# Perceiver layer: the key mask as a 97th row of the stacked score operands, in place of a one-row product per score tile

## The chip, the cores and the metric

The kernel runs on one core of one Trainium2 chip. The metric is the device time of one execution in microseconds (us), as a median of three runs. Beside it stands one profiled execution, with the start and length of every instruction on every engine; all rows shown here are from that one.

The engines are called as the profile calls them: PE is TensorE (matmuls), PEld its weight loads, DVE is VectorE, ACT is ScalarE, POOL is GpSimd, SP is SyncE, which only issues DMAs here. POOL issues DMAs too.

## The reference, cut to what matters

Two layers follow each other: a cross-attention layer with 16 heads of 128, and a Perceiver layer with 16 heads of 32, whose keys are the context (masked) and the latents (not masked). The change touches only the second.

```python
# batch 8, 256 latents, 256 context tokens, D = 512; NH = 16 heads of DH = 32
h = concatenate([ctx, latents], axis=1)                       # 512 keys per batch element
q = (latents @ q_w + q_b).reshape(b, 256, NH, DH)
kv = (h @ kv_w + kv_b).reshape(b, 512, NH, DH, 2)
attn = einsum('bkhd,bnhd->bhkn', q, kv[..., 0]) / DH
full_mask = concatenate([mask.astype(bool), ones((b, 256), bool)], axis=-1)
attn = softmax(where(full_mask[:, None, None, :], attn, -inf))
attn_out = einsum('bhkn,bnhd->bkhd', attn, kv[..., 1]).reshape(b, 256, 512) @ out_w + out_b + latents
out = gelu(rmsnorm(attn_out) @ mlp_w1 + mlp_b1) @ mlp_w2 + mlp_b2 + latents
```

## The kernel before

The batch is worked off in two halves of four elements (1024 tokens). Each half runs the first layer's attention, its MLP, the Perceiver layer (segment "l1") and the second MLP. All products are in fp32r; where more precision is wanted, an operand is split into a high part (written by ACT, rounded) and a low part (the rest, written by DVE or POOL), and three products hi*hi, hi*lo, lo*hi are summed.

**The Perceiver segment.** A half has 8 units (two groups of 8 heads times 4 batch elements); a unit has 8 heads. `L1_PLAN` lists the jobs of all engines in one order, and every engine follows it. At head h of a unit ("step h") PE runs:

- `s`: the scores of the head two ahead, into one of two score buffers in PSUM (2 x [128, 512]);
- two `t` jobs: eight 128x128 transposes of the probabilities of head h;
- a `c` job: the context product of head h-1 (eight matmuls);
- and at some steps one more: `v` twice at step 0 (values), `o` at steps 4 and 5 (output product of the unit before), `q` at steps 2 and 6 and `k` at steps 3 and 7 (queries and keys of four heads of the next unit).

All jobs but `s` write to a ring of four PSUM banks in job order, so a job waits until DVE has read the job four places ahead of it (`ring_free`). In this order the `k` of step 3 or 7 takes the bank that the `q` of the step before had, and the first `v` of step 0 takes the bank of the `k` of step 7.

For each head DVE takes the maximum of the scores (`nmax`, L952), ACT the exponential and row sums (`exps`, L686), DVE the reciprocal (`recip`, L958), POOL the scaling of the probabilities (`norm`, L489), PE the transposes, ACT and DVE the high and low part of the transposed tile (L674, L919), PE the context, ACT and DVE its sum (L674, L1268). For `q` and `k` ACT writes four high parts (L860) and DVE four low parts (L1243), one for each head.

**The score product.** The scores of a head need q*k with three terms, and a head has only 32 columns. So the three terms are stacked on the partitions: `lq` holds hi, lo, hi in rows 0 to 31, 32 to 63, 64 to 95, and `lk` holds hi, hi, lo. ACT and DVE write the first and the low part; POOL copies the repeated high parts with two DMAs for each group of four heads (L607, L608; semaphore `stack_done`). One matmul with 96 rows then gives all three terms. The mask is added by a second matmul of one row: a row of ones in partition 96 times `maskrow` (0 or -1e30 for the 256 context keys), accumulated on top. `maskrow` is made once per half by DVE (`mask_row`, L1219) from the mask that POOL loaded (L560).

**Memory.** All big operands of a segment share one tile, `arena` (13,568 columns). `h1`, the MLP's hidden layer, lay in columns 0 to 4095 and 6160 to 10255 of it, `lq` and `lk` in columns 5120 to 11263.

## Time and profile before

| what | value |
|---|---|
| median of three runs | 3541.81 us (3541.14 to 3543.07) |
| the profiled execution | 3545.18 us, its span 3543.3 us |
| mean granted TensorE clock in it | 0.987 |
| busy: PE, PEld, DVE, ACT, POOL | 96%, 83%, 58%, 48%, 38% |
| DMA | 161.59 MB, mean 46 GB/s |

The span runs from the first to the last instruction; the profiled execution's own time lies 1.9 us above its span. The two Perceiver segments are the stretches from about 1205 to 1584 us and from about 2967 to 3342 us. A busy PE is not a PE at its peak: matmuls are pipelined, and the time from one start to the next tells more than a duration. In a timeline, "[0.53 <-PE scores L1573]" says that the engine sat idle for 0.53 us before the instruction, and what ended the wait. PEclk is the granted clock as a share of 2.4 GHz.

### The profile page before, as it was taken

The numbers are of one execution on the slowest core, as the hardware profiler recorded it, in microseconds if no ns is written. First come the engines' busy times: TensorE is split into PE (matmuls) and PEld (weight loads), VectorE is DVE, ScalarE is ACT, GpSimd is POOL, SyncE is SP. The second block draws the span as 40 slices with busy tenths as digits, with TensorE's granted clock in tenths as the row PEclk, the third lists the DMA queues.
The fourth block names the chain that finished last, engine by engine and source line by source line (L and its number), as shares of the span: only waits on it lengthen the run. The fifth ranks groups of instructions, "written<-read, shape, count | busy, mean of one in ns | idle before, by whom it ended". The sixth has DMA issues, their size and how long they took to land.

```text
span 3543.3 us, 56011 instructions
## 1 busy us (share of the span) xinstructions
PE 3418.6 (96%) x19904; PEld 2936.0 (83%) x19904; DVE 2055.3 (58%) x3568; ACT 1706.7 (48%) x3681; POOL 1362.8 (38%) x1454
## 2 busy tenths in 40 slices
PE   7999999999999999989999999999999999999899
PEld 6888888888878778777878888888888787877777
DVE  5555566555562478874265555665555625788732
ACT  4444444444443477773344444444444435677632
POOL 5333344434342344353153434344343423444421
PEclk9999999999999999999999999999999999999999
DMA  3111111101112211012220101111111112011121
GB/s 112 43 43 37 39 42 32 52 27 51 30 40 63 69 28 40 22 34 84 74 78 27 53 27 45 35 37 48 33 48 33 42 54 78 19 40 25 43 60 39
DMA packets 65823, 161.59 MB, mean 46 GB/s; under 512 B 21456, under 2 KB 21456, under 8 KB 64656
## 3 DMA queue, kind: packets, MB, share of 16 engines
q1 hardware_dynamic: 59136, 135.77, 12.7%
q0 software_dynamic: 6544, 23.91, 2.7%
q8 instruction: 89, 1.46, 0.2%
q14 instruction: 54, 0.44, 0.0%
HBM read 138.68 MB, written 8.39 MB: 42 GB/s over the span
## 4 chain that ended last, share of the span: by engine, by line
PE 83%; DVE 10%; ACT 3%; POOL 3%; issue 2%; DMA 0%; ACTq 0%; SPq 0%; DVEq 0%; POOLq 0%
PE ring L1319 68%; PE ring L1339 6%; PE scores L1319 4%; PE ring L1590 3%; DVE arena L1243 3%; DVE nms L954 2%; DVE nm L952 2%; PE scores L1571 1%; PE scores L1573 1%; POOL hT_lo L473 1%; ACT probs L686 1%; POOL probs L489 1%; DVE res L948 1%; POOL arena L473 1%; DVE arena L919 1%
## 5 line engine op out<-in xcount | busy, mean ns | idle before, releaser
L1319 PE MATMUL ring<-w_hi,arena 128*128 128x512 f32 x2176 | 739.3, 399 | 29.0 <-POOL arena L615 13.6
L456 POOL TENSOR_TENSOR w_lo<-w_raw,w_hi 128x1024 fp32r<-128x1024 f32 (+1 forms) x224 | 507.6, 2269 | 357.9 <-ACT w_hi L664 357.9
L489 POOL TENSOR_SCALAR probs<-probs,rc 128x256 f32<-128x256 f32 (+1 forms) x768 | 411.0, 550 | 405.6 <-DVE rc L958 405.3
L473 POOL TENSOR_TENSOR arena<-tmp,arena 128x512 fp32r<-128x512 f32 x160 | 210.6, 1316 | 900.8 <-ACT arena L681 900.8
L686 ACT ACTIVATE probs<-scores,nms 128x257 f32<-128x257 f32 (+1 forms) x768 | 411.4, 541 | 257.4 <-DVE nms L954 252.2
L1319 PEld LDWEIGHTS ring<-w_hi,arena 128*128 128x128 f32 x2176 | 413.4, 190 | 119.5 <-issue 16.6
L1319 PE MATMUL ring<-hT_hi,w_hi 128*128 128x512 f32 (+1 forms) x1280 | 474.3, 371 | 7.2 <-POOL w_lo L456 3.7
L1319 PE MATMUL ring<-hT_lo,w_hi 128*128 128x512 f32 (+1 forms) x1280 | 471.5, 368 | 0.0
L1319 PE MATMUL ring<-hT_hi,w_lo 128*128 128x512 f32 (+1 forms) x1280 | 471.4, 368 | 0.0
L1319 PE MATMUL ring<-w_lo,arena 128*128 128x512 f32 x1088 | 430.8, 396 | 0.0
L948 DVE TENSOR_TENSOR res<-ring,res 128x512 f32<-128x512 f32 x416 | 285.1, 686 | 234.1 <-PE ring L1319 227.1
L921 DVE SCALAR_TENSOR_TENSOR arena<-ring,pa,arena 128x512 fp32r<-128x512 f32 x256 | 192.0, 750 | 371.2 <-ACT arena L676 371.0
L676 ACT ACTIVATE arena<-ring,pa 128x512 fp32r<-128x512 f32 x256 | 176.2, 689 | 414.2 <-PE ring L1319 414.2
L1339 PE MATMUL ring<-ident,probs 128*128 128x128 f32 x2352 | 324.0, 282 | 27.3 <-DVE arena L921 9.3
L952 DVE TENSOR_REDUCE nm<-scores 128x2 f32<-128x514 f32 (+1 forms) x384 | 331.0, 862 | 31.8 <-PE scores L1573 23.2
L1319 PE MATMUL ring<-w_hi,cT_hi 128*128 128x256 f32 x1152 | 333.8, 290 | 8.7 <-DVE arena L1243 8.5
L919 DVE TENSOR_TENSOR arena<-ring,arena 128x512 fp32r<-128x512 f32 x512 | 328.7, 681 | 8.3 <-ACT arena L674 8.2
L1319 PE MATMUL ring<-w_lo,cT_hi 128*128 128x256 f32 x1152 | 326.6, 284 | 0.0
L1319 PE MATMUL ring<-w_hi,cT_lo 128*128 128x256 f32 x1152 | 326.6, 284 | 0.0
L1339 PEld LDWEIGHTS ring<-ident,probs 128*128 128x128 f32 x2352 | 268.5, 144 | 62.6 <-POOL probs L489 15.6
L664 ACT ACTIVATE w_hi<-w_raw 128x1024 fp32r<-128x1024 f32 x208 | 216.6, 1048 | 212.7 <-PE ring L1319 212.7
L681 ACT ACTIVATE arena<-tmp 128x512 fp32r<-128x512 f32 x160 | 101.4, 634 | 412.5 <-DVE tmp L932 412.5
(95 smaller groups left out, 6545.0 us busy)
## 6 DMA issues: line engine op xcount, KB each, us to landing
w_raw<-wsets SPq DMA_DIRECT2D x208, 512.0 KB, 3.6
vr_raw<-vrows SPq DMA_DIRECT2D x52, 256.0 KB, 3.9
arena<-arena POOLq DMA_DIRECT2D x32, 256.0 KB, 3.1
res<-x SPq DMA_DIRECT2D x16, 256.0 KB, 3.9
latents<-res POOLq DMA_DIRECT2D x4, 1024.0 KB, 4.8
arena<-arena POOLq DMA_DIRECT2D x32, 128.0 KB, 2.2
res<-latents POOLq DMA_DIRECT2D x4, 1024.0 KB, 7.0
out<-res SPq DMA_DIRECT2D x16, 256.0 KB, 2.0
```

The source lines that it names most:

```text
L456: ins = g.tensor_tensor(W[1][:, lo:lo + width], w_raw[:, lo:lo + width], f32(W[0][:, lo:lo + width]), ALU.subtract)
L473: g.tensor_tensor(dst_lo, src, f32(dst_hi), ALU.subtract).then_inc(tmp_done, 1)
L489: ins = g.tensor_scalar(dst[:, q, :], dst[:, q, :], rc[:, j, q:q + 1], 1.0, ALU.mult, ALU.mult)
L664: a_.activation(W[0][:, c], w_raw[:, c], ACT.Copy).then_inc(w_hi[grp], 1)
L676: ins = a_.activation(dst, src, ACT.Identity, bias=bias)
L686: ins = a_.activation(dst[:, q, :], S[sp][:, q, 0:width], ACT.Exp, bias=nms[:, j, q:q + 1], scale=scale, accum_out=rsum[:, j, q:q + 1])
L919: ins = v_.tensor_tensor(dst_lo, src, f32(dst_hi), ALU.subtract)
L921: ins = v_.scalar_tensor_tensor(out=dst_lo, in0=src, scalar=bias, in1=f32(dst_hi), op0=ALU.add, op1=ALU.subtract)
L948: v_.tensor_tensor(res[:, tile, :], ring[s.bank(e)][:, :], res[:, tile, :], ALU.add).then_inc(ring_free, 1)
L952: v_.tensor_reduce(nm[:, j, :], S[sp][:, :, 0:width], AX.X, ALU.max).then_inc(nm_done, 1)
L1319: ins = t_.matmul(dst, lhs[a], rhs[b], start=(k == 0), stop=(k == n - 1))
L1339: ins = t_.transpose(bank[:, c * P:(c + 1) * P], src, ident[:, :])
```

## The change

The one-row product is dropped. `lq` and `lk` get a 97th row (partition 96): ones in `lq`, the mask and zeros in `lk`. One matmul of 97 rows then gives the masked scores. Row 96 of `lq` and the zeros of `lk` (the latent keys) are set by POOL's memsets twice in each half, since the first layer overwrites them; `h1` and the stacks are moved so that the MLP leaves most of that row alone. DVE now makes the mask row in place in `probs`; POOL copies it by DMA to partition 100 of `arena` at the start of the segment, and for every group of four heads a third DMA writes the unit's 256 mask values four times into row 96 of `lk`.

```diff
-        ones = sb("ones", [P, P], F32R)
...
-        h1, _ = take(halves(AW), 0, (4, TOK))
+        h1, _ = take(halves(4 * TOK), 0, (4, TOK))
...
-        lq, at = take([arena], 2 * LW, (2, 4, SEQ))
-        lk, at = take([arena], at, (2, 4, KEYS1))
-        lq, lk = lq[0], lk[0]
+        lv = arena[:, 2 * LW:2 * LW + 4 * VW].rearrange("p (t n) -> p t n", n=VW)
+        LQK, MLP_END = 2 * LW + 4 * VW, 2 * 4 * TOK
+        starts = [LQK + 4 * SEQ, LQK + 8 * SEQ, LQK, LQK + 8 * SEQ + 4 * KEYS1]
+        lq = [arena[:, a:a + 4 * SEQ].rearrange("p (f n) -> p f n", f=4) for a in starts[0::2]]
+        lk = [arena[:, a:a + 4 * KEYS1].rearrange("p (f n) -> p f n", f=4) for a in starts[1::2]]
         QH, QL, QH2 = KH, KH2, KL = [slice(i * DH1, (i + 1) * DH1) for i in range(3)]
-        STACK = slice(0, 3 * DH1)
-        maskrow = arena[MASK_AT:MASK_AT + 1, 2 * LW:2 * LW + HB * SEQ]
+        STACK = slice(0, MASK_AT + 1)
+        INIT = 4
+        mask_raw = probs[MASK_AT:MASK_AT + 1, 0:HB * SEQ]
+        mask_row = arena[MASK_AT + 4:MASK_AT + 5, MLP_END:MLP_END + HB * SEQ]
...
-            g.memset(f32(ones[:, :]), 1.0).then_inc(const_done, 1)
...
# POOL, mlp_in of the first MLP
-                    pool.dma_start(probs[MASK_AT:MASK_AT + 1, 0:HB * SEQ].bitcast(I32), mask[s.h]).then_inc(mask_ld, 16)
+                    pool.dma_start(mask_raw.bitcast(I32), mask[s.h]).then_inc(mask_ld, 16)
+                    pool.wait_ge(w_lo[WK], s.n + 2)
+                    g.memset(f32(arena[MASK_AT:MASK_AT + 1, MLP_END:LQK + 8 * SEQ]), 1.0).then_inc(init_done, 1)
+                    for i in range(2):
+                        g.memset(f32(lk[i][MASK_AT:MASK_AT + 1, :, SEQ:]), 0.0).then_inc(init_done, 1)
+                    pool.wait_ge(init_done, INIT * s.h + 3)
...
# POOL, l1: ahead of the plan, then at each k
+                pool.wait_ge(ring_full, s.src.job(("G", 1, 3)) + 1)
+                pool.wait_ge(mask_done, s.h + 1)
+                alone(pool)
+                pool.dma_start(f32(mask_row), mask_raw).then_inc(mask_st, 16)
+                pool.wait_ge(w_lo[WV], s.n + 1)
+                g.memset(f32(arena[MASK_AT:MASK_AT + 1, LQK:MLP_END]), 1.0).then_inc(init_done, 1)
+                pool.wait_ge(init_done, INIT * (s.h + 1))
+                pool.wait_ge(mask_st, 16 * (s.h + 1))
+                alone(pool)
...
-                        pool.dma_start(f32(lq[QH2, i, :, :]), f32(lq[QH, i, :, :])).then_inc(stack_done, 16)
-                        pool.dma_start(f32(lk[KH2, i, :, :]), f32(lk[KH, i, :, :])).then_inc(stack_done, 16)
+                        b = u % HB
+                        pool.dma_start(f32(lq[i][QH2, :, :]), f32(lq[i][QH, :, :])).then_inc(stack_done, 16)
+                        pool.dma_start(f32(lk[i][KH2, :, :]), f32(lk[i][KH, :, :])).then_inc(stack_done, 16)
+                        pool.dma_start(f32(lk[i][MASK_AT:MASK_AT + 1, :, 0:SEQ]),
+                                       f32(mask_row[:, b * SEQ:(b + 1) * SEQ]).unsqueeze(1).broadcast_to([1, 4, SEQ])
+                                       ).then_inc(stack_done, 16)
...
# DVE
-                v_.tensor_scalar(maskrow, probs[MASK_AT:MASK_AT + 1, 0:HB * SEQ].bitcast(I32), 0, MASKED,
-                                 ALU.is_equal, ALU.mult).then_inc(mask_done, 1)
+                v_.tensor_scalar(mask_raw, mask_raw.bitcast(I32), 0, MASKED, ALU.is_equal, ALU.mult).then_inc(mask_done, 1)
...
-            v_.memset(f32(arena[:, 2 * AW:]), 0.0)
+            v_.memset(f32(lv[:, :, G1 * 64:]), 0.0)
...
# PE
-                            pe.wait_ge(stack_done, 32 * (s.h * 2 * UNITS + 2 * u + i // 4 + 1))
+                            pe.wait_ge(stack_done, 48 * (s.h * 2 * UNITS + 2 * u + i // 4 + 1))
                         if head == 0:
-                            pe.wait_ge(mask_done, s.h + 1)
+                            pe.wait_ge(init_done, INIT * (s.h + 1))
                         pe.wait_ge(exp_done, s.score(head) + 1)
                         for q in range(2):
-                            dst = S[head % 2][:, q, :]
-                            t_.matmul(dst, lq[STACK, i // 4, i % 4, q * P:(q + 1) * P], lk[STACK, i // 4, i % 4, :],
-                                      start=True, stop=False)
-                            ins = t_.matmul(dst[:, 0:SEQ], ones[MASK_AT:MASK_AT + 1, :], maskrow[:, b * SEQ:(b + 1) * SEQ],
-                                            start=False, stop=True)
+                            ins = t_.matmul(S[head % 2][:, q, :], lq[i // 4][STACK, i % 4, q * P:(q + 1) * P],
+                                            lk[i // 4][STACK, i % 4, :], start=True, stop=True)
                         ins.then_inc(s_full, 1)
```

The rest of the diff renames the indices of `lq` and `lk` in ACT's and DVE's writes of the parts (`dst[hi, i, f, :]` becomes `dst[hi, f, :]`), and takes one from the count of `const_done`, since `ones` is gone.

## Rows read from the trace of the kernel before

**Rows 1.** The page, parts 1 and 4: busy engines, and the chain by line.

```profile
PE 3418.6 (96%) x19904; PEld 2936.0 (83%) x19904; DVE 2055.3 (58%) x3568; ACT 1706.7 (48%) x3681; POOL 1362.8 (38%) x1454
...
PE ring L1319 68%; PE ring L1339 6%; PE scores L1319 4%; PE ring L1590 3%; DVE arena L1243 3%; DVE nms L954 2%; DVE nm L952 2%; PE scores L1571 1%; PE scores L1573 1%; POOL hT_lo L473 1%; ACT probs L686 1%; POOL probs L489 1%; DVE res L948 1%; POOL arena L473 1%; DVE arena L919 1%
```

**Rows 2.** Busy time by stretch: start:end, length, each engine, PEclk, DMA.

```profile
core 0: us, PE busy (x) PEld busy (x) DVE busy (x) ACT busy (x) POOL busy (x), PEclk, DMA share, GB/s
1217.00:1252.00 35.00, 31.62 (x161) 25.07 (x160) 25.17 (x44) 25.11 (x53) 16.95 (x20) 0.80 0.07 15
1252.00:1300.40 48.40, 45.26 (x280) 37.96 (x280) 36.33 (x67) 33.89 (x77) 23.04 (x31) 0.89 0.12 31
1346.17:1391.97 45.80, 43.92 (x292) 36.62 (x292) 37.03 (x69) 36.62 (x81) 21.92 (x29) 1.00 0.16 42
2978.67:3009.70 31.03, 27.34 (x160) 21.64 (x160) 24.98 (x45) 25.07 (x53) 16.95 (x20) 0.95 0.09 17
```

**Rows 3.** Line 1573, the one-row product: count, ns min/median/max.

```profile
L1573 PE MATMUL scores<-arena,ones x256: 377/378/578, 1217.4 to 3330.4; 1*128 1x256 f32 x128
```

**Rows 4.** PE's timeline in unit 2, one head: start, us, line, tiles.

```profile
1352.33 0.40 PE L1319 MATMUL ring<-w_hi,arena 128*128 128x512 f32 x1
1352.57 0.40 PE L1571 MATMUL scores<-arena 96*128 96x512 f32 x1
...
1353.21 0.50 PE L1571 MATMUL scores<-arena 96*128 96x512 f32 x1
1353.64 0.38 PE L1573 MATMUL scores<-arena,ones 1*128 1x256 f32 x1
1353.95 1.09 PE L1339 MATMUL ring<-ident,probs 128*128 128x128 f32 x8
...
1355.83 0.28 PE L1319 MATMUL ring<-hT_hi,w_hi 128*128 128x256 f32 x1
```

**Rows 5.** The chain over one unit: shares by line, then start, us.

```profile
by line: PE ring L1319 34.9%; DVE arena L1243 13.1%; PE ring L1590 13.0%; PE ring L1339 11.3%; PE scores L1571 5.8%; PE scores L1573 5.4%; DVE nm L952 5.4%; ACT arena L860 3.0%; POOL probs L489 3.0%; POOL arena L473 2.8%; DVE tmp L932 1.5%;
...
1346.17 1.24 DVE nm L952
...
1367.37 6.02 PE ring L1319 x48
...
1376.17 1.21 PE ring L1590 x8
...
1391.18 0.76 DVE arena L1243
```

**Rows 6.** DVE's timeline in unit 2, the two waits of a stretch.

```profile
1354.06 1.23 DVE L952 TENSOR_REDUCE nm<-scores 128x2 f32<-128x1024 f32 x1 [0.53 <-PE scores L1573]
...
1357.94 1.97 DVE L1243 SCALAR_TENSOR_TENSOR arena<-ring,pa,arena 32x256 fp32r<-32x256 f32 x4 [0.76 <-ACT arena L860]
```

**Rows 7.** POOL's timeline: before a segment, at its start, in unit 2.

```profile
1069.09 0.73 POOL L455 TENSOR_TENSOR vrow<-vr_raw 128x256 f32<-128x256 f32 x1 [3.81 <-ACT w_hi L664]
...
1213.29 0.53 POOL L607 DMA_DIRECT2D arena<-arena  x1 [5.81 <-ACT arena L860]
...
1346.33 0.52 POOL L608 DMA_DIRECT2D arena<-arena  x1
1347.88 1.35 POOL L489 TENSOR_SCALAR probs<-probs,rc 128x512 f32<-128x512 f32 x2 [1.04 <-DVE rc L958]
...
1376.64 1.36 POOL L489 TENSOR_SCALAR probs<-probs,rc 128x512 f32<-128x512 f32 x2 [0.53 <-DVE rc L958]
```

**Rows 8.** DMA issues: count, KB each, median us from issue to landing.

```profile
arena<-arena POOLq DMA_DIRECT2D x32, 256.0 KB, 3.1
...
probs<-mask POOLq DMA_DIRECT2D x2, 4.0 KB, 3.6
```

**Rows 9.** POOL's memset of the ones, 128 columns.

```profile
L434 POOL MEMSET ones<- x1: 204/204/204, 0.9 to 0.9; 128x128 f32 x1
```

**Rows 10.** PE's timeline in unit 0, a head at the lower clock.

```profile
1255.15 1.97 PE L1339 MATMUL ring<-ident,probs 128*128 128x128 f32 x8 [0.90 <-POOL probs L489]
```

More of the change, by code:

```diff
@@ L280, in build @@
         assert at <= LW and 2 * AW <= arena.shape[1]
-        lq, at = take([arena], 2 * LW, (2, 4, SEQ))
-        lk, at = take([arena], at, (2, 4, KEYS1))
-        lq, lk = lq[0], lk[0]
+        lv = arena[:, 2 * LW:2 * LW + 4 * VW].rearrange("p (t n) -> p t n", n=VW)
[3 more added lines that the diff above has]
+        lk = [arena[:, a:a + 4 * KEYS1].rearrange("p (f n) -> p f n", f=4) for a in starts[1::2]]
         QH, QL, QH2 = KH, KH2, KL = [slice(i * DH1, (i + 1) * DH1) for i in range(3)]
-        STACK = slice(0, 3 * DH1)
-        maskrow = arena[MASK_AT:MASK_AT + 1, 2 * LW:2 * LW + HB * SEQ]
-        lv = arena[:, at:at + 4 * VW].rearrange("p (t n) -> p t n", n=VW)
+        STACK = slice(0, MASK_AT + 1)
+        INIT = 4
+        mask_raw = probs[MASK_AT:MASK_AT + 1, 0:HB * SEQ]
+        mask_row = arena[MASK_AT + 4:MASK_AT + 5, MLP_END:MLP_END + HB * SEQ]
         wq, wk, wv = (take(W, 1024 * i, (KD, FEAT))[0] for i in range(3))
@@ L324, in build @@
         part_hi = sem("part_hi")
-        stack_done = sem("stack_done")
+        stack_done, init_done, mask_st = sem("stack_done"), sem("init_done"), sem("mask_st")
         row_done = sem("row_done")
@@ L856, in l1 @@
                         act.wait_ge(ring_full, s.job(e) + 1)
-                        dst, hi, width = (lq, QH, SEQ) if kind == "q" else (lk, KH, KEYS1)
+                        dst, hi, width = (lq[i], QH, SEQ) if kind == "q" else (lk[i], KH, KEYS1)
                         for f in range(4):
                             r, col = slice(f * DH1, (f + 1) * DH1), "qk".index(kind) * G1 + 4 * i + f
-                            ins = a_.activation(dst[hi, i, f, :], bank[r, 0:width], ACT.Identity, bias=pa[r, col:col + 1])
+                            ins = a_.activation(dst[hi, f, :], bank[r, 0:width], ACT.Identity, bias=pa[r, col:col + 1])
                             if f < 3:
@@ L891, in l1 @@
                         hi_of_tmp(s, None, e, hT[0][:, i, pair(0)], tmp[:, s.slot(e), :])
-            act.wait_ge(const_done, 3)
+            act.wait_ge(const_done, 2)
             a_.activation(credit[:, 2:3], ident[:, 0:1], ACT.Copy).then_inc(exp_done, 2)
@@ L1215, in mlp_in, with mask_bias @@
                         add_out(s, None, e, p * TP + k)
-            def mask_row(s):
+            def mask_bias(s):
                 dve.wait_ge(mask_ld, 16 * (s.h + 1))
-                v_.tensor_scalar(maskrow, probs[MASK_AT:MASK_AT + 1, 0:HB * SEQ].bitcast(I32), 0, MASKED,
-                                 ALU.is_equal, ALU.mult).then_inc(mask_done, 1)
+                v_.tensor_scalar(mask_raw, mask_raw.bitcast(I32), 0, MASKED, ALU.is_equal, ALU.mult).then_inc(mask_done, 1)
             def l1(s):
@@ L1238, in l1 @@
                         parts = 3 * (s.h * len(L1_QK) + L1_QK.index(e))
-                        dst, lo, hi, width = (lq, QL, QH, SEQ) if kind == "q" else (lk, KL, KH, KEYS1)
+                        dst, lo, hi, width = (lq[i], QL, QH, SEQ) if kind == "q" else (lk[i], KL, KH, KEYS1)
                         for f in range(4):
@@ L1242, in l1 @@
                             dve.wait_ge(*((part_hi, parts + f + 1) if f < 3 else (hi_done, s.job(e) + 1)))
-                            ins = v_.scalar_tensor_tensor(out=dst[lo, i, f, :], in0=bank[r, 0:width],
-                                                          scalar=pa[hi, col:col + 1], in1=f32(dst[hi, i, f, :]),
+                            ins = v_.scalar_tensor_tensor(out=dst[lo, f, :], in0=bank[r, 0:width],
+                                                          scalar=pa[hi, col:col + 1], in1=f32(dst[hi, f, :]),
                                                           op0=ALU.add, op1=ALU.subtract)
@@ L1279, in l1 @@
                         stage_ln_tile(s, e)
-            v_.memset(f32(arena[:, 2 * AW:]), 0.0)
+            v_.memset(f32(lv[:, :, G1 * 64:]), 0.0)
             v_.memset(credit[:, 3:4], 0.0).then_inc(ring_free, 4)
-            dve.wait_ge(const_done, 3)
+            dve.wait_ge(const_done, 2)
             def do(s, i):
@@ L1297, in do @@
                     if s.kind == "mlp_l1":
-                        mask_row(s)
+                        mask_bias(s)
                     mlp(s, i)
@@ L1606, in l1 @@
                         from_xn(s, e)
-            pe.wait_ge(const_done, 3)
+            pe.wait_ge(const_done, 2)
             def do(s, i):
```

## The prediction

> **What bounds the kernel now.** I read the page first: PE is busy 96% of the span, no other engine over 83% (PEld, the loads beside PE's own matmuls), and the chain of work that ended last is mostly PE, with 4% and 1% and 1% of it in `scores` [rows 1]. This chain shows only that PE matters over the whole run. What the change is worth has to be read from the two Perceiver segments, so I went on to the busy time by stretch. From unit 1 on a unit takes 45.8 us; PE is busy 43.9 us of it, DVE 37.0, ACT 36.6, at a clock of 1.00 (2.4 GHz) [rows 2]. DVE and ACT are thus only about 9 us per unit behind PE. That is the number to keep in mind: whatever PE gains beyond it meets two other engines.
>
> Next, PE's timeline for one head. The pair of score products and their one-row products begin at 1352.57 and the transposes at 1353.95: 1.38 us. An ordinary matmul of 512 columns starts 0.24 us before the next (1352.33 to 1352.57) [rows 4]. So of the 1.38 us only 0.48 is score work; the rest is the one-row product and the changes between 96 rows and one row around it (0.43 us from the second score product to its one-row product).
>
> Last, the chain inside one unit, from one end of DVE's `k` parts (1346.17) to the next (1391.94). PE's score lines hold 5.8% + 5.4% of it, 5.1 us, which is four pairs of eight [rows 5]. The other four pairs are run while the chain is elsewhere: in DVE's and ACT's `k` parts, and in the path from `v` over DVE, ACT and POOL to the context product at 1376.17.
>
> **The change part by part.**
>
> *Removed:* 256 one-row products [rows 3], two for each of 128 heads. The new 97-row product is in no row. Low bound: two matmuls at the ordinary pitch, 0.48 us per head. High bound: each still takes the 0.43 us seen behind the second score product, 0.86. I take 0.48, since the 96-row product at 1352.57 follows a 128-row one at just that pitch [rows 4] and no row change is left. PE's work falls by 1.38 - 0.48 = 0.90 us per head, 115 us in all; by the high bound 0.52 and 67.
>
> *What a steady unit gets of it.* On the chain stand four pairs: 4 x 0.90 = 3.6 us per unit. Two limits take part of that back.
> - From 1346.17 to `q`'s parts at 1357.94 the chain holds two pairs, 1.8 us. But in these 11.8 us DVE waits only 0.53 and 0.76 us [rows 6]; the rest is its own work, so this part can shrink by 1.3 at most. I take 1.1, since PE's way to `q` still goes through POOL's scaling of 1.36 us [rows 7]. Then `v` (6.02 us [rows 5]) follows as now.
> - From the context product at 1376.17 to 1391.94 stand the other two pairs, 1.8. PE would come to the transposes at about 1376.17 + 1.21 + 0.48 = 1377.9 less some overlap, but POOL's scaling of that head lasts to 1376.64 + 1.36 = 1378.0 [rows 5, 7]: 0.2 to 0.4 is lost. Then `k` needs `q`'s bank: PE comes to it 0.48 + 1.88 us (transposes and context, 1353.95 to 1355.83 [rows 4]) behind `q`, while DVE's `q` parts take 1.97 us [rows 6] behind ACT's first: about 0.4 lost. I take 1.0 of 1.8.
>
> Together 2.1 us per unit, so 1.5 of 3.6 are given back; it is between 0.6 (four pairs at 0.52, less the same 1.5) and 3.6. Five whole units of each half run like this one: 10 x 2.1 = 21.
>
> *The start of a segment.* With the same instructions (161 and 160 on PE) the first stretch takes 35.0 us at clock 0.80 in the first half and 31.0 at 0.95 in the second [rows 2]. In the first half the fall to 1.2 GHz comes straight behind two heads' score and one-row products, the first at 1217.4 [rows 3]. Without one-row products I expect it not to come: 4.0 us (bounds 0 and 4.0). Besides, some pairs lie on the chain: 1.4 in each half (0 to 4.5, five pairs). From 1252.0 to 1300.4 the clock is 0.89 and the unit 2.6 us longer than a steady one [rows 2]; I take 4.0 for each half, the 2.1 of a steady unit and 1.9 since at half the clock a pair's cut is larger (bounds 2 and 5.5). The last unit has no `q`, `k`, `v` of a next one beside it: 1.7 for each half (1.1 to 3.6). Sum: 4.0 + 2 x (1.4 + 4.0 + 1.7) = 18.2.
>
> *Added on POOL's queue.* Behind it wait the scaling of every head and the low parts.
> - The third copy: issue 0.53, as the one at 1346.33 (0.52); POOL is then free at 1347.4 and its next work starts at 1347.88 [rows 7], so nothing waits. It lands 3.6 us after its issue, by the mask's load of 4 KB [rows 8], at 1346.85 + 3.6 = 1350.5, and the scores of that group are at 1352.57: 2.1 us of cover. DVE sets both times, so the cover stays. Were it gone, PE's score product would wait, and with it all that follows on PE, 1 us per unit for each us.
> - At the first group of a segment the scores start with the first stretch, at about 1217.0 [rows 2], and the second copy lands at 1213.8 + 3.1 = 1216.9 [rows 7, 8]; the third is issued at 1214.35 and lands at 1217.5 to 1218: 0.5 to 1 us late, once per half. I take 1.0 in all.
> - The copy of the mask and the memset at the start: by POOL's memset of 128 columns in 0.204 us [rows 9] the 768 columns cost 0.2 to 1.2, the copy 0.53 and 3.6 to landing; POOL idles 5.81 us there before the first `k` copy [rows 7]. Hidden.
> - The memsets in the first MLP, 3,328 columns: 0.6 to 5.3 us; POOL idles 3.81 us before the split of `WV` that stands behind them [rows 7], which the next weight set needs, not this one: 0; with that cover gone 1.5 in each half.
>
> *The rest* (layout, `mask_bias`, smaller memset on DVE, no `ones`) removes work that nothing waits for: 0.
>
> *The clock.* Less work on PE with the same waits means more pauses on it. In unit 0, behind a wait of 0.90 us, PE runs at 1.2 GHz: eight transposes took 1.97 us [rows 10] instead of 1.09 [rows 4]. In a steady unit PE waits 45.8 - 43.9 = 1.9 us in all, and the clock is 1.00 [rows 2]. I expect waits up to about 1.7 us (ahead of `v` and ahead of the first context product) between full stretches, and take no price. The Trainium skill, "TensorE: Matmul & The Clock Gate", section "A second HAM failure mode: psum-queue depth-cycling", tells of a kernel that cycles through PSUM banks and whose short pauses between groups of matmuls make the clock swing and cost throughput; this ring of four banks is of that kind. Unit 0's row agrees, the steady units' do not. By that rule the sum is that of the slower rival below.
>
> **Sum.** 21 + 18.2 - 1.0 = 38.2. The profiled execution's 3545.2 becomes 3507.0. Its time lies 3.4 above the median of the runs, 3541.8, so I forecast 3504.
>
> **The rivals.** A change under 0.2%, 7.1 us, can't be told from none.
> - *The forecast:* part of the gain, the rest given back to DVE and the bank ring. 3475 (all bounds of the gain, 10 x 3.6 + 4.0 + 2 x 13.6 = 67 us) to 3525. Chance 0.70.
> - *PE stays the bound:* all 115 us, 3427. For it: PE waits 1.9 us per unit now. Against: DVE's 37.0 us and the four pairs off the chain. Chance 0.10, most of it for a part of the way, near 3460.
> - *Slower, by the clock:* each unit falls to 1.2 GHz as unit 0 does. One such spell per unit costs about 48.4 - 45.8 = 2.6 us, over 14 units 36 us: 3540, no change. Two (ahead of `v` and behind it) cost 73: 3577. It decides from about one spell per unit. For it: unit 0. Against: in steady units the full stretches (`k`, `v`, `q`, `o`) stay. Chance of two or more 0.09, of about one 0.06.
> - *The edit cuts less than it should:* the 97-row product costs 0.86 per pair; the sum falls to about 22 us, 3520. It lies in the forecast. With DVE as the bound at once and under 7 us left: 0.02. What remains, 0.03, are gains from 7 to 17 us.
>
> So faster 0.70 + 0.10 + 0.03 = 0.83, same 0.08, slower 0.09. The range 3470 to 3535 takes in the forecast, the small gains and the nearer part of the second case.
>
> **What would show it.** No one-row products; a pair of score products in about 0.5 us; a steady unit of about 43.7 us at clock 1.00; DVE's share of the chain up, its waits on PE's scores gone, PE's waits on DVE (`ring_free`) up; the third copy landing before its scores except at a segment's first group. Wrong if: the steady unit is under 42.2 us or over 45.2, the clock leaves 1.00 in steady units, or PE waits for a copy in each unit.

## The result, and the profile after

The changed kernel takes 3505.38 us (median of four runs, 3504.48 to 3511.43) against 3541.47 (3539.91 to 3543.07): a ratio of 0.9902, 95% interval 0.9885 to 0.9919, or 36.1 us less. The forecast was 3504. The profiled execution is the slowest of the four: 3511.43 us, span 3509.6, mean granted clock 0.987, where the other three have 0.990 and 0.991.

The page's parts 1 and 4 of the changed kernel stand against [rows 1].

```profile
PE 3309.2 (94%) x19648; PEld 2888.8 (82%) x19648; DVE 2068.0 (59%) x3568; ACT 1707.3 (49%) x3681; POOL 1390.1 (40%) x1495
...
PE ring L1336 68%; PE ring L1356 5%; PE scores L1336 4%; DVE arena L1260 4%; ACT probs L704 2%; DVE nms L972 2%; DVE nm L970 2%; PE ring L1604 1%; ACT arena L878 1%; DVE arena L937 1%; POOL hT_lo L473 1%; POOL probs L489 1%; DVE res L1018 1%; DVE res L966 1%; DVE tmp L961 1%
```

256 matmuls are gone, PE's busy time fell by 109 us, and the Perceiver's score line (L1571 and L1573 before, L1587 now) has left the list of the chain. The span fell by a third of what PE lost. Where the rest went is read from the stretches, in the columns of [rows 2]: the first stretch of each half (from the first scores to the end of `k`), the second of each half, a steady unit of each half.

```profile
1217.20:1246.50 29.30, 22.03 (x146) 19.38 (x146) 24.98 (x44) 24.62 (x53) 17.36 (x21) 0.88 0.08 17
2960.60:2990.35 29.75, 22.24 (x146) 19.64 (x146) 25.30 (x44) 24.59 (x53) 17.34 (x21) 0.89 0.08 16
1246.50:1290.10 43.60, 35.88 (x264) 33.11 (x264) 36.72 (x67) 33.70 (x77) 24.20 (x33) 0.96 0.13 36
2990.35:3035.55 45.20, 37.52 (x264) 34.78 (x264) 36.73 (x66) 33.80 (x77) 24.23 (x33) 0.92 0.14 35
1377.31:1420.93 43.62, 37.20 (x276) 33.87 (x276) 37.52 (x69) 33.70 (x77) 21.29 (x30) 1.00 0.15 37
3079.10:3124.35 45.25, 38.73 (x276) 35.42 (x276) 37.79 (x68) 36.73 (x81) 23.09 (x31) 0.96 0.16 42
```

The steady unit fell from 45.8 to 43.6 us, and in it PE (37.2 us) is now no busier than DVE (37.5). The last row is another matter: a steady unit of the second half, 1.6 us longer at a clock of 0.96, the only one of the ten that looks so; more of it below.

Next the score product itself, and PE's waits in one steady unit: all the waits that the timeline has in 1377 to 1421 us. Seven stand there; one pair of score products is shown with them, and the rows left out (...) hold no wait.

```profile
L1587 PE MATMUL scores<-arena x256: 388/394/797, 1217.2 to 3296.8; 97*128 97x512 f32 x128
```

```profile
1377.46 0.47 PE L1336 MATMUL ring<-w_hi,arena 128*128 128x512 f32 x1 [1.65 <-DVE arena L1260]
1380.46 1.09 PE L1356 MATMUL ring<-ident,probs 128*128 128x128 f32 x8 [0.91 <-DVE gel L1285]
...
1383.74 0.63 PE L1587 MATMUL scores<-arena 97*128 97x512 f32 x2
1384.22 1.09 PE L1356 MATMUL ring<-ident,probs 128*128 128x128 f32 x8
...
1390.24 0.39 PE L1336 MATMUL ring<-cT_hi,w_hi 128*128 128x256 f32 x1 [0.27 <-DVE arena L1260]
...
1397.31 0.36 PE L1336 MATMUL ring<-w_hi,cT_hi 128*128 128x256 f32 x1 [1.65 <-DVE arena L1260]
...
1406.08 1.21 PE L1604 MATMUL ring<-arena 128*128 128x256 f32 x8 [1.45 <-POOL arena L473]
1407.98 1.09 PE L1356 MATMUL ring<-ident,probs 128*128 128x128 f32 x8 [0.22 <-POOL probs L489]
...
1414.01 0.38 PE L1336 MATMUL ring<-cT_hi,w_hi 128*128 128x256 f32 x1 [0.27 <-DVE arena L1260]
```

The pair takes 0.48 us from its start to that of the transposes (1383.74 to 1384.22), where it took 1.38 [rows 4]. Eight pairs make 7.2 us of PE's time per unit. The waits add up to 1.65 + 0.91 + 0.27 + 1.65 + 1.45 + 0.22 + 0.27 = 6.4 us. A steady unit before had three of them, on the same producers; here is PE's timeline of the kernel before, in 3104 to 3150 us (its second half):

```profile
3104.03 0.47 PE L1319 MATMUL ring<-w_hi,arena 128*128 128x512 f32 x1 [0.68 <-DVE arena L1243]
3125.09 0.39 PE L1319 MATMUL ring<-w_hi,cT_hi 128*128 128x256 f32 x1 [0.59 <-DVE arena L1243]
3133.91 1.22 PE L1590 MATMUL ring<-arena 128*128 128x256 f32 x8 [0.50 <-POOL arena L473]
```

That is 1.8 us. So of the 7.2 us that PE lost, 2.2 shorten the unit and 4.6 have become waits (6.4 - 1.8); 0.4 is left over in the overlaps. Three old waits grew by 1.0 us each, and four are new: both `k` for the bank that DVE's `q` parts (L1260) hold, and transposes for POOL's scaling (L489), twice. For the first of these transposes, at 1380.46, the profile names DVE's context sum (L1285). But L1285 ends at 1380.47, just after they began, and in the job order the bank that it frees goes to the next context product. By the kernel's waits the transposes need the scaled probabilities, and POOL has those ready at 1379.05 + 1.36 = 1380.41:

```profile
1379.05 1.36 POOL L489 TENSOR_SCALAR probs<-probs,rc 128x512 f32<-128x512 f32 x2 [0.50 <-DVE rc L976]
```

From DVE's maximum to these transposes it takes 3.12 us (1377.34 to 1380.46), as it did before (1346.17 [rows 5] to 1349.29); there PE came just in time, here it waits 0.91.

The chain over the same unit says which work now sets its length, against [rows 5].

```profile
by line: PE ring L1336 37.9%; DVE arena L1260 24.3%; PE ring L1356 7.1%; PE ring L1604 6.6%; ACT arena L878 5.3%; ACT probs L704 3.3%; POOL probs L489 3.2%; DVE nm L970 2.8%; DVE arena L937 2.7%; issue 2.4%; DVE tmp L950 1.6%; ACT arena L69
...
1377.34 1.24 DVE nm L970
...
1383.91 0.47 PE scores L1587 x2
...
1390.24 3.15 PE ring L1336 x24
...
1397.31 5.99 PE ring L1336 x48
...
1406.56 1.38 POOL probs L489 x2
...
1410.03 1.43 PE ring L1336 x12
...
1414.01 3.15 PE ring L1336 x24
```

One pair of score products is left on it, 0.47 us, where four stood, with 5.1; DVE's `q` and `k` parts went from 13% to 24%. Cut at the ends of PE's jobs, the chain lost 0.87 us from the maximum to the end of `q` (11.23 to 10.36), 0.43 from there to the end of `k`, nothing from `k` to `v`, 0.50 from `v` to the second `q` and 0.42 from there to the second `k`: 2.2.

Last POOL's queue, as in [rows 7], and the new DMAs, as in [rows 8].

```profile
1207.41 0.53 POOL L596 DMA_DIRECT2D arena<-probs  x1
1207.98 0.73 POOL L598 MEMSET arena<- 1x768 f32 x1
...
1214.27 0.53 POOL L624 DMA_DIRECT2D arena<-arena  x1
...
1334.32 0.52 POOL L624 DMA_DIRECT2D arena<-arena  x1
1335.34 1.37 POOL L489 TENSOR_SCALAR probs<-probs,rc 128x512 f32<-128x512 f32 x2 [0.51 <-DVE rc L976]
```

```profile
arena<-arena POOLq DMA_DIRECT2D x32, 4.0 KB, 2.8
...
arena<-probs POOLq DMA_DIRECT2D x2, 4.0 KB, 3.1
```

The third copy lands 2.8 us after its issue. In a unit that is 1334.32 + 2.8 = 1337.1, 2.9 us ahead of the first scores that need it, at 1340.04, and POOL still waits 0.51 us for DVE behind the issue: hidden. At the segment's start it is 1214.27 + 2.8 = 1217.1, and the first scores begin at 1217.18 (1217.02 before): 0.2 us.

### The profile page after: what moved, and what is told of

It reads as the page before. It is cut to its first block, busy times and chain, and to the rows that moved or that the text cites. A ratio compares the mean times of both kernels' runs of the same rounds, so it can differ in the third digit from the quotient of the medians.

```text
span 3509.6 us, 55546 instructions
## 1 busy us (share of the span) xinstructions
PE 3309.2 (94%) x19648; PEld 2888.8 (82%) x19648; DVE 2068.0 (59%) x3568; ACT 1707.3 (49%) x3681; POOL 1390.1 (40%) x1495
## 4 chain that ended last, share of the span: by engine, by line
PE 78%; DVE 12%; ACT 5%; POOL 2%; issue 2%; DMA 0%; ACTq 0%; SPq 0%; DVEq 0%; POOLq 0%
PE ring L1336 68%; PE ring L1356 5%; PE scores L1336 4%; DVE arena L1260 4%; ACT probs L704 2%; DVE nms L972 2%; DVE nm L970 2%; PE ring L1604 1%; ACT arena L878 1%; DVE arena L937 1%; POOL hT_lo L473 1%; POOL probs L489 1%; DVE res L1018 1%; DVE res L966 1%; DVE tmp L961 1%
## 5 line engine op out<-in xcount | busy, mean ns | idle before, releaser
L1336 PE MATMUL ring<-w_hi,arena 128*128 128x512 f32 x2176 | 739.4, 399 | 40.6 <-DVE arena L1260 19.8
L489 POOL TENSOR_SCALAR probs<-probs,rc 128x256 f32<-128x256 f32 (+1 forms) x768 | 413.4, 556 | 366.0 <-DVE rc L976 365.7
L1336 PEld LDWEIGHTS ring<-w_hi,arena 128*128 128x128 f32 x2176 | 413.5, 190 | 132.0 <-issue 28.1
```

The source lines that it names most:

```text
L489: ins = g.tensor_scalar(dst[:, q, :], dst[:, q, :], rc[:, j, q:q + 1], 1.0, ALU.mult, ALU.mult)
L1336: ins = t_.matmul(dst, lhs[a], rhs[b], start=(k == 0), stop=(k == n - 1))
```

## The experiments

The kernels of one group ran with the same runs of the kernel before, whose medians were 3542.4 for the first four, 3542.3 for the next four and 3543.9 for the last two. A unit runs from one end of DVE's `k` parts to the next, in the profiled execution.

**The transport alone: the kernel before without the one-row products.**

```diff
-                            t_.matmul(dst, lq[STACK, i // 4, i % 4, q * P:(q + 1) * P], lk[STACK, i // 4, i % 4, :],
-                                      start=True, stop=False)
-                            ins = t_.matmul(dst[:, 0:SEQ], ones[MASK_AT:MASK_AT + 1, :], maskrow[:, b * SEQ:(b + 1) * SEQ],
-                                            start=False, stop=True)
+                            ins = t_.matmul(dst, lq[STACK, i // 4, i % 4, q * P:(q + 1) * P], lk[STACK, i // 4, i % 4, :],
+                                            start=True, stop=True)
```

> The kernel before with its 256 one-row products left out and nothing else changed: the mask is not applied at all, so the scores are unmasked. It has neither the 97th row nor its copies and memsets. Theory (the gain is the one-row products' time on PE, less what DVE and the bank ring give back; the mask's transport is hidden): same as the changed kernel within 4 us, 3501 to 3509, a steady unit of 43.6 us. Rival (the copies, the memsets or their waits take back part of what PE gains): clearly faster than the changed kernel, by 10 us or more, a steady unit of 43.0 or less.

Measured: 3501.64 us (3498.16 to 3510.48), ratio 0.9883, 0.9867 to 0.9900. The interval overlaps that of the changed kernel. Its steady units are 43.56, 43.72, 43.89, 43.89 and 43.53 us in the first half, those of the changed kernel 43.53, 43.71, 43.62, 43.87 and 43.57. Copies, memsets and layout thus cost nothing in a unit; over the whole run the medians are 3.7 us apart, which these intervals don't tell from nothing.

**The switching of rows: both score products, then both one-row products.**

```diff
-                            dst = S[head % 2][:, q, :]
-                            t_.matmul(dst, lq[STACK, i // 4, i % 4, q * P:(q + 1) * P], lk[STACK, i // 4, i % 4, :],
-                                      start=True, stop=False)
-                            ins = t_.matmul(dst[:, 0:SEQ], ones[MASK_AT:MASK_AT + 1, :], maskrow[:, b * SEQ:(b + 1) * SEQ],
-                                            start=False, stop=True)
+                            t_.matmul(S[head % 2][:, q, :], lq[STACK, i // 4, i % 4, q * P:(q + 1) * P],
+                                      lk[STACK, i // 4, i % 4, :], start=True, stop=False)
+                        for q in range(2):
+                            ins = t_.matmul(S[head % 2][:, q, 0:SEQ], ones[MASK_AT:MASK_AT + 1, :],
+                                            maskrow[:, b * SEQ:(b + 1) * SEQ], start=False, stop=True)
```

> The kernel before with the same four products per head in another order: both score products, then both one-row products, so two changes of the number of rows per head in place of four. Theory (what the pair costs is mostly the changes of rows): by the intervals of the trace 0.24 + 0.43 + 0.11 + 0.31 = 1.09 us per head in place of 1.38, a cut of 0.29; four pairs stand on a unit's chain and no limit is reached yet: 1.2 us per unit, a steady unit of 44.6, about 18 us in all, 3523. Rival (the product itself costs the time, whatever stands beside it): no change, 3541. Rival (PE alone sets the time): 128 x 0.29 = 37 us, 3504.

Measured: 3513.05 us (3511.61 to 3515.16), ratio 0.9917, 0.9901 to 0.9934; steady unit 44.3. PE's timeline of one head:

```profile
1342.65 0.63 PE L1570 MATMUL scores<-arena 96*128 96x512 f32 x2
1343.21 0.50 PE L1573 MATMUL scores<-arena,ones 1*128 1x256 f32 x2
1343.64 1.09 PE L1339 MATMUL ring<-ident,probs 128*128 128x128 f32 x8
```

The group takes 0.99 us in place of 1.38, with all its four products still there. So 0.39 of the 0.90 us per head came from the alternating order, and 0.51 from the one-row products with the two changes of rows that are left. The new order also parts each one-row product from the score product whose tile it adds to; that this costs the time, and not the change of rows, is not excluded, but 24 products of `k` that add up in one bank run in 3.15 us, 0.13 each (the chain above). Two thirds of the change's steady gain (1.5 of 2.2 us) can be had by reordering four lines, without a 97th row. The total fell further than expected, since the first stretch (from the first maximum) fell from 32.5 to 27.4 us and the second from 48.4 to 44.5: the granted clock there is 0.89 and 0.96, not 0.80 and 0.89.

**More PE work: the score product twice.**

```diff
-                            ins = t_.matmul(S[head % 2][:, q, :], lq[i // 4][STACK, i % 4, q * P:(q + 1) * P],
-                                            lk[i // 4][STACK, i % 4, :], start=True, stop=True)
+                            for _ in range(2):
+                                ins = t_.matmul(S[head % 2][:, q, :], lq[i // 4][STACK, i % 4, q * P:(q + 1) * P],
+                                                lk[i // 4][STACK, i % 4, :], start=True, stop=True)
```

> The changed kernel with each 97-row score product run twice into the same place (same result), so PE has 0.48 us more per head, without any change of rows. Theory (PE no longer sets the whole unit; 1.5 us per unit of its gain are given back to waits, which can take up work again): 4 x 0.48 = 1.9 per unit on the chain less what the waits hide, so 0.4 to 1.0 us per unit, 8 to 16 us in all, 3513 to 3522. Rival (PE still sets the time): 128 x 0.48 = 61 us, 3567. Rival (PE has no share any more): no change, 3505.

Measured: 3504.88 us (3503.81 to 3507.95), ratio 0.9895, 0.9878 to 0.9911: no slower than the changed kernel, where 8 to 16 us were expected. Windows of a steady unit of each half:

```profile
1335.08:1379.23 44.15, 40.34 (x292) 37.00 (x292) 37.64 (x68) 36.65 (x81) 23.13 (x31) 1.00 0.17 44
3073.71:3117.86 44.15, 40.33 (x292) 37.00 (x292) 37.66 (x68) 36.64 (x81) 23.14 (x31) 1.00 0.17 43
```

Eight pairs more, 3.8 us of PE's work, lengthen an undisturbed unit by 0.45 (43.53 to 43.97 for the first steady unit). The waits of 6.4 us take up most of the rest. In this kernel's own chain four groups of score products stand again, one of them the pair that stood there before. So at the other three PE's path was shorter than the path through the other engines by no more than the doubled pair's 0.47 us. And the second half's unit of 45.2 us and its second stretch of 45.2 are gone (44.15 and 43.0): with more work PE holds its clock there. From the first to the last maximum the first half is 3.5 us longer than in the changed kernel (331.6 to 335.1), the second as long (335.5 and 335.4): there the longer units and the clock cancel. So inside the segments the doubling cost 3.5 us; the two spans, 3506.1 against 3509.6, differ the other way by what lies outside them, and that the medians agree within 0.5 us is partly luck.

**DVE as the limit: the maximum over half the keys, after and before.**

```diff
-            def nmax(b, j, sp, width, scale):
+            def nmax(b, j, sp, width, scale, first=0):
...
-                v_.tensor_reduce(nm[:, j, :], S[sp][:, :, 0:width], AX.X, ALU.max).then_inc(nm_done, 1)
+                v_.tensor_reduce(nm[:, j, :], S[sp][:, :, first:width], AX.X, ALU.max).then_inc(nm_done, 1)
...
-                        nmax(s.score(head), head % 4, head % 2, KEYS1, SCALE1)
+                        nmax(s.score(head), head % 4, head % 2, KEYS1, SCALE1, SEQ)
```

> The changed kernel with DVE's maximum taken over the 256 latent keys only in place of all 512 keys (the shift of the softmax; the probabilities are the same as long as nothing overflows). DVE's reduction falls from 1.23 to about 0.65 us per head, 4.7 us per unit. Theory (DVE takes back what PE gained): a steady unit falls from 43.6 to about 41.5, 32 us in all, 3473 (3460 to 3488). Rival (latencies and the bank ring set the unit, not DVE's amount of work): only the one maximum per unit that stands on the chain counts, 0.6 per unit, 8 us in all, 3497.

> The kernel before with the same short maximum over the 256 latent keys (one-row products kept). Theory (there PE sets the unit, DVE waits for it): only the maxima on the chain count, 5.4% of 45.8 us being two of them per unit: at most 1.2 us per unit, about 14 us in all, 3527 (3522 to 3535). If DVE were the bound before the change as well: as much as in the changed kernel, 32 us, 3510.

Measured: after, 3497.13 us (3493.31 to 3502.20), ratio 0.9870, 0.9854 to 0.9887; before, 3522.66 (3521.38 to 3524.69), ratio 0.9943, 0.9926 to 0.9959. The windows of one steady unit of the changed kernel with the short maximum:

```profile
1333.07:1376.21 43.14, 37.15 (x276) 33.98 (x276) 33.44 (x68) 36.59 (x81) 23.04 (x31) 1.00 0.18 44
```

DVE is 4.3 us less busy, and the unit only 0.55 shorter (43.0 to 43.4 where the clock is 1.00). So the amount of DVE's work is not what holds the unit. Only the one maximum on the chain counts, the 1.24 us at 1377.34, halved; the scaled probabilities come earlier by it, and PE's wait of 0.91 us for them falls to 0.43. In the kernel before, the steady unit lost 0.16 us (45.8 to 45.63), as PE's own work stood right behind. So its total lies in the expected range by luck: the sum had two maxima per unit, but only one opens a unit's chain (the other L952 of the 5.4% opens the next), and it gave little. Its 19 us lie elsewhere. In the first half the second stretch fell from 48.4 to 45.3 and the first, from the first maximum, from 32.5 to 28.1; some 7 us lie outside the segments. The clock is the likely cause: in the windows of these two stretches it is 0.94 and 0.96, against 0.80 and 0.89 [rows 2].

```profile
1216.34:1247.02 30.68, 27.57 (x161) 21.86 (x160) 22.49 (x44) 24.93 (x53) 16.90 (x20) 0.94 0.09 20
1247.02:1292.33 45.31, 42.60 (x280) 35.95 (x280) 33.31 (x67) 33.78 (x77) 22.99 (x31) 0.96 0.12 32
```

**The clock at the start: no one-row products for the first two heads of each half.**

```diff
-                            t_.matmul(dst, lq[STACK, i // 4, i % 4, q * P:(q + 1) * P], lk[STACK, i // 4, i % 4, :],
-                                      start=True, stop=False)
-                            ins = t_.matmul(dst[:, 0:SEQ], ones[MASK_AT:MASK_AT + 1, :], maskrow[:, b * SEQ:(b + 1) * SEQ],
-                                            start=False, stop=True)
+                            plain = head < 2
+                            ins = t_.matmul(dst, lq[STACK, i // 4, i % 4, q * P:(q + 1) * P],
+                                            lk[STACK, i // 4, i % 4, :], start=True, stop=plain)
+                            if not plain:
+                                ins = t_.matmul(dst[:, 0:SEQ], ones[MASK_AT:MASK_AT + 1, :],
+                                                maskrow[:, b * SEQ:(b + 1) * SEQ], start=False, stop=True)
```

> The kernel before without the one-row products of the first two heads of each half only (four products in each; these heads of the first batch element stay unmasked). Theory (in the first half the fall of the clock behind 1217 comes from the run of score and one-row products): the fall does not come, the first stretch (scores of the first head to the end of DVE's k parts at head 3 of unit 0) takes 31 us in place of 35.0 in the first half and 30 to 31 as before in the second, 4 to 5 us in all, 3537. Rival (the fall has another cause): 1 to 2 us in each half at most, the first stretch 33 to 34 us with the fall still there.

Measured: 3535.36 us (3532.74 to 3542.55), ratio 0.9982, 0.9973 to 0.9992: 6 to 7 us for eight products out of 256. Windows of its first two stretches, against [rows 2]:

```profile
1217.50:1248.02 30.52, 26.98 (x156) 21.61 (x156) 24.73 (x44) 24.84 (x53) 16.86 (x20) 0.89 0.09 17
1248.02:1293.75 45.73, 42.50 (x280) 35.85 (x280) 36.11 (x67) 33.75 (x77) 22.97 (x31) 0.96 0.12 33
```

The clock goes from 0.80 to 0.89 and from 0.89 to 0.96, the second stretch from 48.4 to 45.7 us in both halves, and the units behind it stay at 45.8. So the time of the theory came, but not its reason: the fall to 1.2 GHz is still there, only shorter. Four early products in each half are enough to change the clock of the stretches behind them, but they are not needed for the fall or its length: the kernel before with the short maximum keeps them all and has 0.94 and 0.96. What both edits have in common is not shown; both also move the work behind them in time.

**The bank: `k` ahead of the context product.** In the job order `k` then takes another bank than `q`'s, and stands ahead of `c` on every engine; at steps 3 and 7, then at step 3 alone.

```diff
+            if u < UNITS - 1 and h in (3, 7):
+                plan.append(("k", u + 1, h // 4))
             if u or h:
                 plan.append(("c", u, h - 1) if h else ("c", u - 1, G1 - 1))
...
-            if u < UNITS - 1 and h in (2, 3, 6, 7):
+            if u < UNITS - 1 and h in (2, 6):
```

> The changed kernel with k put ahead of the context product c in steps 3 and 7 on every engine, so that k takes the bank that c had in the step before and not that of q, and starts on PE 1 us earlier. Theory (the q to k adjacency in the bank ring gives back part of PE's gain; DVE waits 2.3 us per unit ahead of its q and k parts): 1.0 to 1.5 us per unit less, a steady unit of 42.3, 12 to 20 us in all, 3485 to 3493. Rival (the first v of the next step now waits for c's sum, which DVE does behind k): 0.4 us later per unit there, what is gained at k lost at v, under 0.5 us per unit, 3500 to 3508.

> As the one before, at step 3 only, so that v keeps the bank it has in the changed kernel. Theory: 0.5 to 0.8 us per unit, 7 to 11 us in all, 3494 to 3499; faster than with both steps if v loses more at step 7 than k gains.

Measured: both, 3501.25 us (3497.79 to 3507.81), ratio 0.9890, 0.9873 to 0.9906; step 3 alone, 3496.56 (3495.60 to 3502.94), ratio 0.9876, 0.9860 to 0.9893. The shortest units are 42.7 and 42.8 us, 0.8 less than 43.6, so the place of `k` in the order is on the chain. But others are 44 to 45 us, with spells at 1.2 GHz in them. With both steps the total is the rival's, but not for its reason: the best units gained more than its 0.5. The edit also moves ACT's and DVE's work on `k` ahead of that on `c`; how much of the 0.8 is the bank and how much this order was not separated. The trace of step 3 alone shows that it is not the bank alone, for which PE waited 0.27 us in the changed kernel: over the unit from 3020.86 to 3063.67 PE's `k` of step 3 has left the chain. From the end of `q` to the end of `k`'s parts the chain takes 8.31 us there in place of 9.47, with DVE's maximum and low parts on it; 0.44 is lost again ahead of the other `q`, where DVE now does the context sum before its maximum.

**Both at once, and the clock under it.** The last two kernels start from `k` ahead at step 3: one adds the short maximum, the other the doubled score product, with the edits shown above.

> The changed kernel with `k` ahead of the context product at step 3 and the maximum of the Perceiver scores taken over the 256 latent keys alone (the context half is left out of the maximum, so another, still valid shift is used). If the gain is limited by a chain of single waits through the bank ring, each worth its own length, the two edits add: 0.8 us a unit for `k` (best unit 42.8 against 43.6) and 0.55 us for the maximum, so an undisturbed steady unit of about 42.3 us, and 8.8 + 8.3 us less than the changed kernel: about 3488. If one of them only took what the other takes too (both shorten the same stretch between two jobs of PE), the unit stays near 42.8 and the time near 3496. By the clock (a lighter unit falls to 1.2 GHz for a while more often) the gain in the unit is eaten up: 3497 or more, with units of 44 to 45 us among the 42.3.

> The changed kernel with `k` ahead of the context product at step 3 and each score product run twice, the second over the first with the same result. It asks whether the spells at 1.2 GHz in the steady units of the kernel with `k` ahead (granted clock under 1 at 1274.8, 1288.5, 3138.5 and 3152.1 us, units of 44.9, 45.1 and 44.0 us among 42.8 to 43.7) come from PE's pauses. If they do, more work on PE in the same places takes them away: no spell inside the steady units, every unit at 43.0 to 43.5 us (42.8 and the 0.45 us that the doubled product cost in the changed kernel), and a total of 3494 to 3500 in spite of 61 us more of matmuls. If the spells have another cause, they stay, and the total rises by the doubled products' 0.45 us for each of 14 units and more: 3503 or above.

Measured: with the short maximum, 3503.30 us (3492.73 to 3509.43), ratio 0.9883, 0.9865 to 0.9901. Two neighbouring units and a later one:

```profile
1285.31:1327.56 42.25, 36.83 (x276) 33.91 (x276) 33.24 (x69) 33.50 (x77) 18.07 (x27) 1.00 0.09 20
1327.56:1371.32 43.76, 38.51 (x276) 35.16 (x276) 33.55 (x68) 35.35 (x78) 22.74 (x30) 0.96 0.17 44
...
3108.88:3154.25 45.37, 39.82 (x276) 36.73 (x276) 33.63 (x68) 34.56 (x80) 21.24 (x30) 0.92 0.14 36
```

The chain of single waits holds: 0.8 and 0.55 add up, to 42.25 us where the clock is 1.00. But the total is no better than that of either edit alone, as the third theory had it: units of 43 to 45 us at 0.96 and 0.92 eat it up, most of all in the second half.

With the score product twice, 3503.70 us (3498.92 to 3507.47), ratio 0.9881, 0.9865 to 0.9896; a steady unit of each half:

```profile
1332.27:1375.88 43.61, 40.28 (x292) 36.93 (x292) 37.63 (x69) 35.72 (x80) 23.11 (x31) 1.00 0.18 44
3076.21:3119.72 43.51, 40.17 (x292) 36.91 (x292) 37.65 (x69) 35.70 (x80) 23.12 (x31) 1.00 0.17 44
```

Every unit from the second on lies between 43.41 and 43.78, at 1.00. With more matmuls in the same places the spells are gone, as in the changed kernel with the score product twice. That speaks for PE's pauses, but rests on one profiled execution of each kernel, and the doubling changes PE's work and its pauses together. The total missed its 3494 to 3500; alone it would fit the rival's 3503 or above. Two of the four runs took 3499 and 3500 us, two 3507; the profiled one, of 3507.37 us, has spells at 1.2 GHz from 30 to 41 and between 2300 and 2325 us, outside the Perceiver segments and far from the edit.

The fastest kernels here are thus the changed one with `k` ahead at step 3 (3496.56 us) and the one with the short maximum (3497.13 us), 8 to 9 us below the change; their intervals overlap each other's and that of the change.

## Why the prediction came out as it did

- **The pair, 0.48 us.** As forecast: the 97-row product follows at the ordinary pitch. PE's busy time fell by 109 us, against the 115 estimated.
- **The steady unit, 43.7 us.** 43.53 to 43.87 where the clock is 1.00. The prediction gave 1.1 us to the part up to `v` and 1.0 to the part behind it; the chain lost 1.30 (0.87 + 0.43) and 0.92. Both limits named for the second part show as PE's waits: 0.27 us for `q`'s bank, where 0.4 was estimated, and 0.22 for POOL's scaling, where it was 0.2 to 0.4. The first part's reason was half right. That "PE's way to `q` still goes through POOL's scaling" holds: 3.12 us from DVE's maximum to the transposes, before and after. But up to the end of `q` the chain before held one pair (1352.73), not the two of the prediction, and 0.87 of its 0.90 came through. The other (1357.41) stands between `q` and `k`, where 0.43 came through: `q`'s bank is the limit there as well, not only in the second part. That "the rest is its own work" holds for the one maximum on the chain, not for DVE as a whole: with 4.3 us less of DVE's work the unit shrank by 0.55. The 9 us of "only about 9 us per unit behind PE" is a slip: DVE's 37.0 lies 8.8 behind the unit's 45.8, but 6.9 behind PE's 43.9. PE lost 6.7 of busy time and is now level with DVE. Even so no new engine is the bound; the runs show a chain of single waits, through the ring and POOL's scaling, with DVE, ACT, POOL and PE all at 86% of the unit or less.
- **The start of the first half.** The step "without one-row products I expect it not to come" failed. The fall to 1.2 GHz still comes, later and shorter: the stretch has a clock of 0.88, not 0.80, so about 7 us at 1.2 GHz in place of 14 by these clocks. It shrank by 5.7 us nonetheless, against 4.0 + 1.4 forecast, and in the second half by 1.3 against 1.4, though the clock there went from 0.95 down to 0.89, about 6.5 us at 1.2 GHz in place of 3. So the 1.4 for the pairs looks too small and the 4.0 for the clock too large, and that their sum lies near the measured 5.7 is luck. The second stretches lost 4.8 and 3.3 us against 4.0 each, the last units 1.4 and 1.1 against 1.7.
- **The clock in steady units.** The step "waits up to about 1.7 us between full stretches, and take no price" gave the waits rightly (the longest is 1.65), but not the clock: one unit of the second half holds a spell at 1.2 GHz, at 1.6 us, so five units there gave 9.1 us and not 10.5. This is the "slower" rival's mechanism, once in ten units instead of twice in each. Here is the spell, in PE's timeline and in windows just before it and in it:

```profile
3107.88 1.21 PE L1604 MATMUL ring<-arena 128*128 128x256 f32 x8 [1.45 <-POOL arena L473]
3108.93 0.63 PE L1587 MATMUL scores<-arena 97*128 97x512 f32 x2
3109.80 1.97 PE L1356 MATMUL ring<-ident,probs 128*128 128x128 f32 x8 [0.23 <-POOL probs L489]
```

```profile
3106.50:3109.70 3.20, 1.68 (x10) 1.25 (x10) 2.70 (x6) 2.99 (x8) 2.60 (x3) 1.00 0.03 10
3109.70:3113.10 3.40, 3.31 (x16) 3.31 (x17) 3.30 (x7) 2.65 (x7) 3.10 (x5) 0.50 0.02 5
```

The waits are those of the unit shown above, 1.45 and 0.22 us; behind them eight transposes take 1.97 us here and 1.09 there. Yet in nine units of ten the same waits leave the clock at 1.00. It isn't chance alone, as the same unit of the second half is long in the kernel without one-row products (45.29 us) and in the changed one with the short maximum (44.66); what picks it is open. The Trainium skill, "TensorE: Matmul & The Clock Gate", section "A second HAM failure mode: psum-queue depth-cycling", tells of throughput lost when short pauses between groups of matmuls make the clock swing; the unit of 45.2 us agrees with it, the nine others of 43.5 to 43.9 don't.
- **Transport on POOL's queue.** Hidden, as forecast: 2.8 us to landing, against the 3.6 taken. The late copy at the start cost 0.2 us in each half, where 1.0 was taken for both.
- **The sum.** From the first scores to the last maximum the halves are shorter by 22.5 (356.4 to 333.9) and 14.7 us (352.5 to 337.8), 37.2 together, against 38.2. The profiled spans differ by only 33.7: the rest, 3.5, was lost outside the segments. One place of it is the stretch of the second half around 2300 us, whose code is untouched; the windows show the kernel before and then the changed one.

```profile
2323.00:2349.00 26.00, 24.22 (x128) 19.96 (x128) 17.79 (x28) 11.72 (x28) 20.69 (x19) 1.00 0.26 77
```

```profile
2300.70:2326.70 26.00, 22.96 (x104) 19.87 (x104) 17.95 (x26) 10.01 (x25) 19.51 (x18) 0.80 0.27 82
```

The medians, 36.1 us apart, lie between the two. So the total is close to the forecast partly by luck, as misses of 1 to 2 us have both signs: the first and second stretches gave 15.1 against 14.8, in shares other than forecast, the steady units 19.8 against 21 and the last units 2.5 against 3.4.

## What to carry to other kernels

Work taken off the busiest engine is worth only what of it stands on the chain of one steady unit, up to the next producer's own time: list the engine's waits in that unit before and after, and their growth plus the shorter unit should account for the work removed (here 4.6 + 2.2 of 7.2 us). To see which engine limits a unit, halve one of its instructions: a unit that shrinks by one instance and not by all of them is a chain of latencies, not a busy engine. Where the profile names what ended a wait, compare the end of that work with the start behind it and with the kernel's own waits: a name that ends too late is not the cause. When a lighter PE starts to pause, look at the granted clock unit by unit; two sound edits that add up in an undisturbed unit may add to nothing in the total.

## What the runs showed of the hardware that was not expected

- A product of one row between products of 96 is dear by the order, not only by its own work: grouping two of each saved 0.39 us per head without removing any, 1.38 to 0.99.
- More matmuls beside waits can be nearly free. Running each score product twice (61 us of matmuls in all) left the total of the changed kernel where it was (3504.88 against 3505.38), and that of the one with `k` ahead 7 us higher (3503.70 against 3496.56, where the intervals overlap at 0.9865 to 0.9893). No steady unit of either fell below 1.00, while units of both kernels without the doubling did.
- A small edit at the start of a half can move the granted clock over the next two stretches: from 0.80 and 0.89 to 0.89 and 0.96 without eight of the 256 one-row products (6 to 7 us in all), and to 0.94 and 0.96 with all of them and a shorter maximum on DVE.
